# Cross attention over 77 keys: sixteen heads' probabilities in pieces of 128 columns

### What is the reference?

```python
x = x + xattn_L0(layernorm(x), ctx)      # 16 heads of 8, mask given, biases on q, k, v, o
x = x + ffn_L0(layernorm(x))             # 6 layers of local attention and a gated MLP
x = x + xattn_L1(layernorm(x), ctx)      # 16 query heads of 64, one k and one v for all, causal mask
x = x + ffn_L1(layernorm(x))             # 4 rounds over 4 experts

def xattn_L0(q, k, v):
    qh, kh, vh = heads(q @ w_q.T + b_q), heads(k @ w_k.T + b_k), heads(v @ w_v.T + b_v)
    attn = softmax(where(mask, qh @ kh.T / sqrt(8), -inf))
    return merge(attn @ vh) @ w_o.T + b_o

def xattn_L1(Q, K, V):
    q, k, v = heads(Q @ W_q), K @ W_k, V @ W_v
    attn = softmax(where(causal, q @ k.T / sqrt(64), -1e9))
    return merge(attn @ v) @ W_o
```

### What does the change do?

In both cross attentions the 16 x 77 = 1232 probability columns of a token tile are no longer transposed head by head (16 transposes of 77 columns) but in ten pieces, nine of 128 columns and one of 80. They pass through PSUM in three groups of four, four and two pieces, where there were four groups of four heads. U has its rows in the same layout, and is made in four fills of three, three, two and two pieces. The output product sums over ten pieces in place of sixteen heads. In the first attention the values are written out masked by head (1232 columns) on VectorE for each batch, and multiplied with the transposed output weights; the set-up of head-masked weights is gone. In the second, the two masked halves of the values lie in a padded tile, so that a piece that crosses a border of a pair of heads is the sum of two matmuls (17 matmuls of 128 columns in place of 16).

```diff
+HS = H * SK
+CHUNKS = [(i * P, min(P, HS - i * P)) for i in range((HS + P - 1) // P)]
+TURNS = [(0, 4), (4, 4), (8, 2)]
+UJ = [(0, 3), (3, 3), (6, 2), (8, 2)]
...
-                    wo_heads = b_("wo_heads", [P, H, P])
...
-                    kv, vv = b_("kv", [P, H, SK]), b_("vv", [P, SK])
+                    kv, vv = b_("kv", [P, H, SK]), b_("vv", [P, H, SK])
...
-                    kv, vv = b_("kv", [P, 2, SK]), b_("vv", [P, 2, SK])
+                    kv, vpad = b_("kv", [P, 2, SK]), b_("vpad", [P, P + 2 * SK + P])
+                    vv = vpad[:, P:P + 2 * SK].rearrange("p (a s) -> p a s", s=SK)
...
-                U = b_("U", [SK, H, P])
+                U = b_("U", [P, len(CHUNKS), P])
...
-                pT = b_("pT", [SK, 2, H, P])
+                pT = b_("pT", [P, 2, len(CHUNKS), P])
...
-                        dve.wait_ge(wt_done, 1)
-                        nc.vector.tensor_tensor(wo_heads[:, :, :], woT[:, :].unsqueeze(1).broadcast_to([P, H, P]),
-                                                table("heads8").unsqueeze(2).broadcast_to([P, H, P]), ALU.mult)
+                    else:
+                        nc.vector.memset(vpad[:, :], 0.0)
...
                     def make_u(g):
-                        if first:
-                            rhs = wo_heads[:, 4 * g:4 * g + 4, :].rearrange("p h o -> p (h o)")
-                            fill(lambda t: product(t, vv[:, :], rhs))
-                            return
-
-                        def heads(bank):
-                            for i in range(4):
-                                h = 4 * g + i
-                                last = nc.tensor.matmul(bank[0:SK, i * P:(i + 1) * P], vv[:, h % 2, :], wo[:, h // 2, :],
-                                                        start=True, stop=True)
+                        c0, nc_ = UJ[g]
+
+                        def rows(bank):
+                            for i in range(nc_):
+                                at, w = CHUNKS[c0 + i]
+                                if first:
+                                    parts = [(vv[:, :, :].rearrange("p h s -> p (h s)")[:, at:at + w], woT[:, :])]
+                                else:
+                                    pairs = range(at // (2 * SK), (at + w - 1) // (2 * SK) + 1)
+                                    parts = [(vpad[:, P + at - 2 * SK * p:P + at - 2 * SK * p + w], wo[:, p, :]) for p in pairs]
+                                for k, (lhs, rhs) in enumerate(parts):
+                                    last = nc.tensor.matmul(bank[0:w, i * P:(i + 1) * P], lhs, rhs,
+                                                            start=(k == 0), stop=(k == len(parts) - 1))
                             return last
-                        fill(heads)
+                        fill(rows)
...
-                            for i in range(4):
-                                last = nc.tensor.transpose(bank[0:SK, i * P:(i + 1) * P], ex[:, jo, 4 * g + i, :], ident)
+                            e = ex[:, jo, :, :].rearrange("p h s -> p (h s)")
+                            c0, nc_ = TURNS[g]
+                            for i in range(nc_):
+                                at, w = CHUNKS[c0 + i]
+                                last = nc.tensor.transpose(bank[0:w, i * P:(i + 1) * P], e[:, at:at + w], ident)
...
-                            for h in range(4 * g, 4 * g + 4):
-                                last = nc.tensor.matmul(psum[7][:, 0:P], U[:, h, :], pT[:, jo % 2, h, :],
-                                                        start=(h == 0), stop=(h == H - 1))
-                            if g == 3:
+                            c0, nc_ = TURNS[g]
+                            for k in range(c0, c0 + nc_):
+                                w = CHUNKS[k][1]
+                                last = nc.tensor.matmul(psum[7][:, 0:P], U[0:w, k, :], pT[0:w, jo % 2, k, :],
+                                                        start=(k == 0), stop=(k == len(CHUNKS) - 1))
+                            if g == len(TURNS) - 1:
...
-                            nc.scalar.activation(pT[:, jo % 2, 4 * g:4 * g + 4, :].rearrange("p h o -> p (h o)"),
-                                                 bank[0:SK, :], ACT.Copy).then_inc(free, 1)
+                            c0, nc_ = TURNS[g]
+                            nc.scalar.activation(pT[:, jo % 2, c0:c0 + nc_, :].rearrange("p c o -> p (c o)"),
+                                                 bank[:, 0:nc_ * P], ACT.Copy).then_inc(free, 1)
...
                             wait(dve, o_done, u * NT - 2)
+                            masked(vv, vT, b).then_inc(vv_in, 1)
                             if first:
-                                nc.vector.tensor_copy(vv[:, :], vT[:, b, :]).then_inc(vv_in, 1)
                                 prepared(dve, u, 0)
...
-                            else:
-                                masked(vv, vT, b).then_inc(vv_in, 1)
```

More of the change, by code:

```diff
@@ L1643, in cross @@
                 prep = Ring(c, nc, f"{kind}_prep", [psum[5], psum[6]], NG + 4 + NG, 4 + NG)
-                pt = Ring(c, nc, f"{kind}_pt", [psum[3], psum[4]], 8, 16)
+                pt = Ring(c, nc, f"{kind}_pt", [psum[3], psum[4]], 2 * len(TURNS), 4 * len(TURNS))
                 def load(sp):
@@ L1837, in step @@
                         for g in range(4):
-                            if g < 3:
+                            if g + 1 < len(TURNS):
                                 turn(g + 1)
-                            outputs(g)
+                            if g < len(TURNS):
+                                outputs(g)
                             if j == 1 and S_:
@@ L1879, in take_u @@
                     def take_u(g):
-                        take(U[:, 4 * g:4 * g + 4, :].rearrange("p h o -> p (h o)"), 4 * P, rows=SK)
+                        c0, nc_ = UJ[g]
+                        take(U[:, c0:c0 + nc_, :].rearrange("p c o -> p (c o)"), nc_ * P)
                     def step(u, j):
```

### Where does the old version spend its time?

How to read it: one execution, slowest core, us unless ns; L and a number is a source line. 1 busy time by engine, 2 the same in 40 slices (tenths; PEclk the granted TensorE clock), 3 DMA queues, 4 the chain that set the end, 5 groups by cost and what they waited for, 6 DMA issues and landing times. The chain is left out here.

```text
span 3014.8 us, 61122 instructions
## 1 busy us (share of the span) xinstructions
PE 2748.8 (91%) x18503; PEld 2062.5 (68%) x18503; DVE 2239.9 (74%) x4276; ACT 2180.2 (72%) x5745; POOL 1742.5 (58%) x1696
## 2 busy tenths in 40 slices
PE   6995999899988999799988999799997898999998
PEld 4674777677766777577767777577774786666666
DVE  4547988688887888588877888588873545676766
ACT  2443888688886888588877888588882445776775
POOL 1446877677777777677777777677770440010100
PEclk8996999899998999899998999899998998999999
DMA  1002000000001000000001000000001000000000
GB/s 32 1 1 66 7 7 6 24 20 6 5 5 33 13 6 6 23 20 6 6 4 33 13 6 6 3 20 6 6 4 44 1 1 1 1 1 1 0 0 14
DMA packets 43575, 34.36 MB, mean 11 GB/s; under 512 B 9517, under 2 KB 40035, under 8 KB 42595
## 3 DMA queue, kind: packets, MB, share of 16 engines
q1 hardware_dynamic: 43363, 32.32, 3.7%
HBM read 21.81 MB, written 1.05 MB: 8 GB/s over the span
## 5 line engine op out<-in xcount | busy, mean ns | idle before, releaser
L1005 ACT ACTIVATE loc_ex<-loc_sm,loc_mx 128x160 f32<-128x160 f32 (+1 forms) x1536 | 624.4, 411 | 1.4 <-DVE loc_mx L1173 0.9
L1404 POOL TENSOR_TENSOR loc_ex<-loc_ex,loc_rr 128x1024 f32<-128x1024 f32 x192 | 363.7, 1895 | 265.4 <-DVE loc_rr L1147 263.7
L1378 POOL TENSOR_TENSOR loc_qk<-loc_qk,loc_rn 128x512 f32<-128x512 f32 x384 | 398.8, 1070 | 171.9 <-DVE loc_rn L1098 171.8
L1367 POOL TENSOR_TENSOR loc_qk<-loc_qk,loc_t 128x512 f32<-128x512 f32 x384 | 476.3, 1268 | 4.3 <-DVE loc_t L1116 4.3
L740 PE MATMUL banks<-loc_wh,loc_xh 128*128 128x512 f32 x576 | 294.5, 511 | 103.1 <-POOL loc_wl L1355 92.8
L951 ACT ACTIVATE loc_sq<-banks 128x512 f32<-128x512 f32 x384 | 226.1, 595 | 156.2 <-PE banks L740 151.0
L968 ACT ACTIVATE loc_pT<-banks 128x512 f32<-128x512 f32 x384 | 227.0, 591 | 132.9 <-PE banks L752 132.8
L1114 DVE TENSOR_TENSOR loc_qk<-banks,loc_tab 128x512 f32<-128x512 f32 x384 | 263.5, 686 | 76.0 <-ACT loc_sq L951 72.2
L1159 DVE TENSOR_TENSOR loc_sm<-banks,cst 128x960 f32<-128x960 f32 (+3 forms) x288 | 286.4, 995 | 21.8 <-PE banks L820 21.7
L1173 DVE TENSOR_REDUCE loc_mx<-loc_sm 128x6 f32<-128x960 f32 (+3 forms) x288 | 287.1, 997 | 9.1
L1005 ACT ACTIVATION_READ_ACCUMULATOR loc_ex<-loc_sm,loc_mx 128x1 f32 x1536 | 293.3, 191 | 0.0
(11 more groups left out here) (249 smaller groups left out, 6446.2 us busy)
## 6 DMA issues: line engine op xcount, KB each, us to landing
loc_wraw<-L_ffn_Wqkv SPq DMA_DIRECT2D x6, 1536.0 KB, 6.5
loc_Vb<-loc_V SPq DMA_DIRECT2D x288, 32.0 KB, 1.9
loc_wo<-L_ffn_Wo SPq DMA_DIRECT2D x6, 512.0 KB, 4.3
loc_w<-L_ffn_W SPq DMA_DIRECT2D x6, 341.0 KB
moe_w<-L_ffn_W SPq DMA_DIRECT2D x1, 1024.0 KB
out<-otok SPq DMA_DIRECT2D x4, 256.0 KB, 2.5
cst<-shape_tables SPq DMA_DIRECT2D x1, 829.0 KB, 4.4
loc_w<-L_ffn_W SPq DMA_DIRECT2D x6, 128.0 KB
```

The lines of the kernel that those rows point to most:

```text
L1005: last = nc.scalar.activation(ex[:, jt % 2, i, lo:W + P], sm[:, i // 2, i % 2, lo:W + P], ACT.Exp, bias=mx[:, jt % 2, i:i + 1], accum_out= ...
L1367: g.tensor_tensor(x, x, t2[:, s, :, :], ALU.add).then_inc(join_in.sem, 1)
L1378: g.tensor_tensor(x, x, rn[:, jn % 2, at:at + 8].unsqueeze(2).broadcast_to([P, 8, DH]), ALU.mult)\
L1404: g.tensor_tensor(e, e, inv.unsqueeze(2).broadcast_to([P, 8, P]), ALU.mult).then_inc(p_in.sem, 1)
```

### How long did it take before?

| what | value |
| --- | --- |
| median of 3 runs | 3016.46 us (3008.92 to 3017.84) |
| the profiled execution: its own time, its span | 3016.63 us, 3014.8 us |
| TensorE matmul busy | 2748.8 us (91% of the span) |
| VectorE busy | 2239.9 us (74%) |
| ScalarE busy | 2180.2 us (72%) |
| GpSimd busy | 1742.5 us (58%) |
| mean granted clock of TensorE | 0.955 |
| first denominator reduction to the last, first cross attention | starts at 57.7 and 210.6 us, 16 of them |
| the same, second cross attention | starts at 2337.6 and 2481.6 us, 16 of them |

### What was predicted before the run?

The prediction took a serial circle through VectorE, GpSimd and ScalarE, not TensorE's total, to pace both cross attentions. Its terms, 12.6 + 12.7 + 5 - 5, gave about 25 us less: 2991 us, range 2976 to 3008.

### Faster or slower?

New time over old: 0.9917, so faster.

The changed kernel took 2989.39 us (median of 4 runs, 2986.53 to 2992.53) beside 3015.72 us for the kernel before (4 runs, 3008.92 to 3017.84): a ratio of 0.9917, 95% interval 0.9898 to 0.9936. The profiled execution has a span of 2986.8 us, 28.0 us less than before.

What follows compares the result with a forecast made beforehand.

Steps and rivals of the forecast that it cites:

- the two drains: Drains at each end of the attention loops: about 4 us gained together.
- the circle through VectorE, GpSimd and ScalarE: Both cross attentions: reductions on VectorE, subtraction on GpSimd, exponential on ScalarE, then next denominator; 8.33 us per plain step.
- the plain steps: Steps of both cross attentions that make neither U nor G: some 2 us less TensorE work buys nothing.
- U and G steps of the second attention: Three batches, about 3 us per U step and 1.2 us per G step: 12.6 us gained.
- the hold: In U and G steps ScalarE first empties TensorE's banks, in order, before the exponential; most of this should go.
- U and G steps of the first attention: Three batches, 2.1 us each for U and, by estimate, for G: 12.7 us gained.
- the rival that was named: Idle TensorE gets its lower clock in the loops; half of 32 steps 3.5 us longer, 3047 us; slower 0.06.
- the masked value write of the first attention: 1232 elements on VectorE inside the circle, three or four times about 1.4 us: 5 us lost.
- 1 to 2 us from the set-up: Dropping the set-up of head-masked weights: 1 to 2 us gained.

### Why was the prediction right?

2991 us were forecast and 2989.4 us measured, 26.3 us gained against 25. The main cause is the one named: shorter TensorE work let ScalarE come sooner to its exponential in the steps that make U or G. The second attention kept that gain: its stretch from first to last denominator fell from 143.99 to 127.64 us, and with the work of TensorE's six transposes and twelve output records put back alone, as idle products in every step, it rose to 140.41 us and the kernel to 3005.2 us. ScalarE's shorter copies, put back alone, moved it by 0.03 us. In the first attention the steps that make U gave 9.8 us as well, but longer G steps and the value write took 7.9 us of them back.

With TensorE's work back in every step the kernel was still 13.5 us below the kernel before on the same chip (3018.7 us). Its trace beside that of the kernel before puts 8.9 us in the two drains, in which nothing was put back.

- That the circle through VectorE, GpSimd and ScalarE sets the plain steps, so that the shorter TensorE work buys nothing there: right for the steps themselves. Putting that work back in these steps alone left each kind of them as it was in the second attention (25.60 and 33.13 us in sum against 25.59 and 33.15). The steps behind them did change, as the next but one point says.
- About 12.6 us from U and G steps of the second attention: 16.1 us, mis-sized. The U steps gave 8.5 us against 9 forecast. The G steps gave 7.6 us against 3.6: two of them gave the 1.2 us forecast, but the first had taken 13.49 us before, behind a stretch at a granted clock of 0.50 to 0.51 (2350.0 to 2358.0 us). The same step took 9.09 us with all of TensorE's work put back, so some 4 us of the gain are this long step not coming back.
- How the hold was thought to work was too narrow. It is not only the work inside the U step. With the work put back inside U and G steps a U step of the second attention took 10.65 us, with it put back only in the other steps 9.6 to 10.1, with both 12.1 to 12.2, against 8.65: the holds add. TensorE comes late out of the step before, and ScalarE then waits for its transposes ahead of the first copy of the U step: 1.35 us with the work back in the other steps and 1.44 us with it back in all, where the changed kernel has no wait.
- About 12.7 us from U and G steps of the first attention: 7.4 us. The U steps gave 9.8 us instead of 6.3, one of them having been long before (13.56 us, in a stretch at a granted clock of 0.76). The G steps, for which a gain of 2.1 us each was estimated, became 2.4 us longer in sum. This was the term that failed. TensorE, with less to do, stood idle for 2.85 us ahead of such a step and got the lower clock of 1.2 GHz in it; at full clock, with idle products in the steps that make neither U nor G, a G step took 9.2 us instead of 10.6 to 11.8, and the four steps of that kind 35.77 instead of 41.50 us. Even at full clock that is only 3.3 us less than the 39.09 us before, where 6.3 were estimated.
- So the rival that was named, the lower clock for a TensorE with idle time, is real. It took 5.7 us in the three G steps and 1.6 us in one U step of the second attention (10.22 instead of 8.65 us, with a granted clock of 0.61 from 2363.6 to 2368.0 us), not the 56 us that the rival needed. The kernel before had paid as well: its two long steps above stand some 3 and 4 us over the others of their kind, so in these two executions the lower clock took about 7 us from either kernel.
- About 5 us lost to the masked value write of the first attention: 5.5 us in the three first steps of later batches, 39.94 against 34.47 us; with the write back to 77 columns they took 34.47 again, and the kernel 2984.3 us. The sum is right by luck: it was thought of as about 1.4 us a batch, and was 1.1, 1.1 and 3.3 us.
- About 4 us from the drains, 1 to 2 us from the set-up: 7.2 and 2.6 us by the two traces. No run took these apart, and the 2.6 us are not shown: in the other six kernels, which all keep the changed set-up, the first denominator began anywhere from 53.8 to 57.6 us, against 55.1 in the changed kernel and 57.7 before.

That the sum came within 2 us is therefore in part luck: errors of some 3 to 5 us in single terms, in both directions, cancelled.

That a piece of 128 rows costs TensorE no more than a head of 77 can be read from eight transposes (`cst`, `C_ex`) and eight output records (`C_pT`, `C_U`) of either kernel. Timeline of the kernel before:

```profile
2388.48 1.04 PE L1814 MATMUL banks<-cst,C_ex 128*77 128x128 f32 x8
...
2391.20 1.06 PE L1825 MATMUL banks<-C_pT,C_U 77*128 77x128 f32 x8
```

and of the changed kernel:

```profile
2402.00 1.06 PE L1836 MATMUL banks<-C_pT,C_U 128*128 128x128 f32 x8
...
2408.09 1.04 PE L1823 MATMUL banks<-cst,C_ex 128*128 128x128 f32 x8
```

Loading a piece of U took 192 ns in the median, as for a head's 77 rows. The Trainium skill, "TensorE: Matmul & The Clock Gate", section "LDWEIGHTS (loading the stationary operand)", says that the load's time goes with the columns and not with the rows; on the rows the trace agrees. On the columns it does so only in part: the loads that make U took 148 ns for 77 columns and 192 for 128, but those of the transposes 148 for 77 and 141 for 128.

### What carries over to other kernels?

Look for the step in which an in-order engine has to empty another's buffers before it reaches its link of the serial circle: work that is free in the plain steps of a loop can lengthen such a step, and a delay carried over from the step before counts there too. When TensorE's work is cut below what paces a loop, look at the granted clock of the steps behind the new idle time, since part of the gain can be paid back there. And a write that a new layout needs should be priced where it stands in the circle, by its twin's row.

### What did the runs show of the hardware?

A TensorE with less to do got the lower clock: in the changed kernel a pair of 128x462 records took 1.75 us behind an idle time of 2.85 us and 0.94 us a few microseconds on, and idle products in other steps kept the granted clock at 1.00 and shortened steps that they weren't in. One idle time alone does not settle it: 2.27 us of it at the start of the second attention were followed by a granted clock of 0.50 in the kernel before (2350.0 to 2353.5 us) and of 1.00 in the kernel with TensorE's work back in every step (2344 to 2356 us).

VectorE and GpSimd hold each other up when both work on two SBUF operands, and in the two batches below the one that began first ran undisturbed and the other paid. Timeline of the kernel before, first attention, mask addition and GpSimd's scaling in two batches:

```profile
133.09 2.25 POOL L2004 TENSOR_TENSOR A_ex<-A_ex,A_rden 128x1232 f32<-128x1232 f32 x1 [4.84 <-DVE A_rden L1942]
133.14 3.50 DVE L1948 TENSOR_TENSOR A_mask_b<-A_mask_b,A_maskf 128x1232 f32<-128x1232 f32 x1
...
175.24 1.43 DVE L1948 TENSOR_TENSOR A_mask_b<-A_mask_b,A_maskf 128x1232 f32<-128x1232 f32 x1
175.35 3.42 POOL L2004 TENSOR_TENSOR A_ex<-A_ex,A_rden 128x1232 f32<-128x1232 f32 x1 [4.75 <-DVE A_rden L1942]
```

In the first batch shown VectorE came 0.05 us after GpSimd and its addition took 3.50 us; in the other it came 0.11 us earlier and took 1.43 us, and GpSimd's scaling, which the circle doesn't need at once, 3.42 us. The step was 9.82 us long there instead of 12.32. The Trainium skill, "SBUF — State Buffer", section "Who interferes with whom", says that a VectorE operation with two SBUF inputs and a GpSimd operation that reads SBUF exclude each other, and that the order of issue decides who is blocked; the trace agrees. In the changed kernel the value write begins ahead of the scaling, the scaling ahead of the mask addition, and the third batch lost its good order: 13.12 us, 3.3 of the 5.5 us that the write cost.
